# Graph attention kernel: probabilities split before the turn, and turned by transposing DMA transfers instead of TensorE

## The edit

The exponential's result is now split before it is turned: ScalarE copies it to f16 in natural order (p_high), GpSimd subtracts that copy (p_low, in place of VectorE's pT_low), and SyncE issues two transposing transfers for each tile, 128 x 768 f16 each (turn). TensorE's six transposes, their PSUM tile and ScalarE's copy out of it go; the sums' PSUM tile gets two buffers. In TensorE's list the sums of a tile (pv) come about a third of a step later, and so do VectorE's divisions; GpSimd's list is put in another order, with the bias sum of the next step (add_bv) before the last residual.

```diff
@@ -158,6 +158,8 @@
         NJ = HEADS // 2
         sc = a.sb("scores", [P, 2, NJ, P], F32)
         mx = a.sb("row_max", [P, 2, HEADS], F32)
+        pnh = a.sb("p_high", [P, 2, NJ, P], F16)
+        pnl = a.sb("p_low", [P, 2, NJ, P], F16)
         pth = a.sb("pT_high", [P, 2, NJ, P], F16)
         ptl = a.sb("pT_low", [P, 2, NJ, P], F16)
         rs = a.sb("row_rec", [P, 2, HEADS], F32)
@@ -167,11 +169,9 @@
         zT_ps = a.ps("zT_ps", [P, TOK])
         pr_ps = [a.ps(f"proj_ps{n}", [P, TOK]) for n in range(2)]
         s_ps = a.ps("score_ps", [P, 2 * 512])
-        p_ps = a.ps("pT_ps", [P, 2 * 512])
-        o_ps = a.ps("pv_ps", [P, 512])
+        o_ps = [a.ps(f"pv_ps{n}", [P, 512]) for n in range(2)]
         s3 = s_ps[:, 512 - KC * P:512 + KC * P].rearrange("p (j c) -> p j c", j=NJ)
-        p3 = p_ps[:, 0:NJ * P].rearrange("p (j c) -> p j c", j=NJ)
-        o3 = o_ps[:, 0:HEADS * VW].rearrange("p (h c) -> p h c", h=HEADS)
+        o3 = [o[:, 0:HEADS * VW].rearrange("p (h c) -> p h c", h=HEADS) for o in o_ps]
         sem = a.sem
...
@@ -215,9 +216,19 @@
                              adj_v[0]).then_inc(adj_in, 16)
             sp.dma_start(xin[:, 1], x_v[1]).then_inc(x_in[1], 16)
+            def turn(s, t):
+
+                reach(sp, pv_done, TILES * s.i + t - 1)
+                sp.wait_ge(pl_done, TILES * s.i + t + 1)
+                for to, of in ((pth, pnh), (ptl, pnl)):
+                    sp.dma_start_transpose(out=to[:, t % 2], in_=of[:, t % 2].rearrange("p j c -> p (j c)"))\
+                        .then_inc(pT_in[t % 2], 16)
+
             def body(s):
                 ahead, prev = s.plus(2), s.plus(-1)
+                if 0 <= s.b < STEPS:
+                    turn(s, 0)
                 if 0 <= s.b and ahead.b < STEPS:
                     sp.wait_ge(z_done, TILES * (s.i + 1))
@@ -229,9 +240,14 @@
                     for n in range(2):
                         sp.dma_start(adjb[n * NODES:(n + 1) * NODES, :].rearrange("q (g k) -> q g k", g=GPS),
                                      adj_v[ahead.i]).then_inc(adj_in, 16)
+                if 0 <= s.b < STEPS:
+                    turn(s, 1)
                 if prev.b >= 0:
                     sp.wait_ge(x1_done, TILES * (prev.i + 1))
                     sp.dma_start(x1_v[prev.i], x1b[:, prev.par]).then_inc(x1_out[prev.par], 16)
+                if 0 <= s.b < STEPS:
+                    turn(s, 2)
+                    turn(s, 3)
             all_steps(body, FIRST, LAST)
             for n in range(2):
@@ -278,6 +294,12 @@
                 g.tensor_tensor(sv, sv, mx[:, t % 2, :].unsqueeze(2).to_broadcast([P, HEADS, NODES]),
                                 ALU.subtract).then_inc(sub_done, 1)
+            def p_low(s, t):
+
+                pool.wait_ge(ph_done, TILES * s.i + t + 1)
+                reach(pool, pT_in[t % 2], PT * ((TILES * s.i + t) // 2))
+                g.tensor_tensor(pnl[:, t % 2], sc[:, t % 2], pnh[:, t % 2], ALU.subtract).then_inc(pl_done, 1)
+
             def residual(s, t):
                 pool.wait_ge(o_done, TILES * s.i + t + 1)
@@ -304,20 +326,27 @@
                 if main:
                     subtract(s, 0)
                 if tail:
-                    residual(prev, 2)
-                if main:
+                    p_low(prev, 3)
+                if main:
+                    p_low(s, 0)
                     subtract(s, 1)
                 if tail:
+                    residual(prev, 2)
+                if main:
+                    p_low(s, 1)
+                if tail:
                     residual(prev, 3)
-                if nx.b >= 1 and nx.b < STEPS:
-                    add_bv(nx)
                 if main:
                     subtract(s, 2)
                 if ah.b < STEPS:
                     ln(ah)
                 if main:
+                    p_low(s, 2)
+                    residual(s, 0)
                     subtract(s, 3)
-                    residual(s, 0)
+                if nx.b >= 1 and nx.b < STEPS:
+                    add_bv(nx)
+                if main:
                     residual(s, 1)
             pool.wait_ge(const_set, 2)
@@ -360,9 +389,10 @@
                 act.wait_ge(sub_done, TILES * s.i + t + 1)
                 s_.activation(sc[:, t % 2], sc[:, t % 2], ACT.Exp).then_inc(exp_done, 1)
-            def pT_high(s, t):
-                act.wait_ge(pT_done, TILES * s.i + t + 1)
-                s_.copy(pth[:, t % 2], p3).then_inc(pTh_done, 1)
+            def p_high(s, t):
+                act.wait_ge(exp_done, TILES * s.i + t + 1)
+                reach(act, pT_in[t % 2], PT * ((TILES * s.i + t) // 2))
+                s_.copy(pnh[:, t % 2], sc[:, t % 2]).then_inc(ph_done, 1)
             def body(s):
                 prev, nx, ah = s.plus(-1), s.plus(1), s.plus(2)
@@ -371,23 +401,20 @@
                 if turn:
                     zT_high(nx, 0)
                     zT_high(nx, 1)
-                if tail:
-                    pT_high(prev, 3)
                 if turn:
                     zT_high(nx, 2)
                 if main:
                     exp(s, 0)
+                    p_high(s, 0)
                 if proj:
                     proj_high(nx, 0)
                     proj_high(nx, 1)
                 if main:
-                    pT_high(s, 0)
                     exp(s, 1)
+                    p_high(s, 1)
                 if proj:
                     proj_high(nx, 2)
                     proj_high(nx, 3)
-                if main:
-                    pT_high(s, 1)
                 if proj:
                     proj_high(nx, 4)
                 if norm:
@@ -398,18 +425,18 @@
                     proj_high(nx, 5)
                 if main:
                     exp(s, 2)
+                    p_high(s, 2)
                 if proj:
                     proj_high(nx, 6)
                 if norm:
                     normalise(ah, 3)
                 if proj:
                     proj_high(nx, 7)
-                if main:
-                    pT_high(s, 2)
                 if proj:
                     proj_high(nx, 8)
                 if main:
                     exp(s, 3)
+                    p_high(s, 3)
                 if proj:
                     proj_high(nx, 9)
@@ -468,7 +495,7 @@
                 if t == 0:
                     dve.wait_ge(mask_done, s.i + 1)
-                reach(dve, pT_done, TILES * s.i + t - 1)
+                reach(dve, pl_done, TILES * s.i + t - 1)
                 m = mask[:, s.par, P * t:P * t + P].unsqueeze(1).to_broadcast([P, NJ, P])
                 v.scalar_tensor_tensor(out=sc[:, t % 2], in0=s3, scalar=sscale[:, 0:1], in1=m,
                                        op0=ALU.mult, op1=ALU.add).then_inc(s_evac, 1)
@@ -477,18 +504,14 @@
                 v.tensor_reduce(mx[:, t % 2, :], sc[:, t % 2].rearrange("p j (g k) -> p (j g) k", g=PER_TILE),
                                 AX_X, ALU.max).then_inc(mx_done, 1)
-            def pT_low(s, t):
-                dve.wait_ge(pTh_done, TILES * s.i + t + 1)
-                v.tensor_tensor(ptl[:, t % 2], p3, pth[:, t % 2], ALU.subtract).then_inc(pTl_done, 1)
-
             def divide(s, t):
                 dve.wait_ge(pv_done, TILES * s.i + t + 1)
-                v.reciprocal(rs[:, t % 2, :], o3[:, :, HD]).then_inc(rs_done, 1)
+                v.reciprocal(rs[:, t % 2, :], o3[t % 2][:, :, HD]).then_inc(rs_done, 1)
                 dve.wait_ge(rs_done, TILES * s.i + t + 1)
                 reach(dve, x1_done, TILES * s.i + t - 1)
-                v.tensor_tensor(on[:, t % 2, :].rearrange("p (h d) -> p h d", h=HEADS), o3[:, :, 0:HD],
+                v.tensor_tensor(on[:, t % 2, :].rearrange("p (h d) -> p h d", h=HEADS), o3[t % 2][:, :, 0:HD],
                                 rs[:, t % 2, :].unsqueeze(2).to_broadcast([P, HEADS, HD]),
                                 ALU.mult).then_inc(o_done, 1)
@@ -503,44 +526,36 @@
                 if turn:
                     zT_low(nx, 1)
                     zT_low(nx, 2)
+                if main:
+                    mask_scores(s, 1)
+                if proj:
+                    proj_low(nx, 0)
                 if tail:
-                    pT_low(prev, 3)
                     divide(prev, 2)
-                if main:
-                    mask_scores(s, 1)
+                if proj:
+                    proj_low(nx, 1)
+                if norm:
+                    stats(ah)
+                if proj:
+                    proj_low(nx, 2)
+                if main:
+                    mask_scores(s, 2)
                 if tail:
                     divide(prev, 3)
                 if proj:
-                    proj_low(nx, 0)
-                    proj_low(nx, 1)
-                if main:
-                    pT_low(s, 0)
-                if norm:
-                    stats(ah)
-                if proj:
-                    proj_low(nx, 2)
-                if main:
-                    mask_scores(s, 2)
-                if proj:
```

(117 more changed lines are left out.)

## What the kernel has to compute

```python
def gnn(x, adj, Wq, bq, Wk, bk, Wv, bv, beta):        # x: layer-normalised input, b = 128 graphs
    q, k, v = (split_heads(x @ W + b) for W, b in ((Wq, bq), (Wk, bk), (Wv, bv)))
    scores = einsum('bhqd,bhkd->bhqk', q, k) / sqrt(32)
    scores = scores + beta * adj[:, None]
    scores = where(adj[:, None] > 0, scores, -9e15)
    probs = softmax(scores, axis=-1)
    return merge_heads(einsum('bhqk,bhkd->bhqd', probs, v))

x = x + gnn(layernorm(x), adj, ...)
x = x + mix(x, ...)          # second phase: routed attention, third phase: the MLP; not touched here
```

## Baseline

| what | value |
|---|---|
| time, median of 3 runs | 1929.24 us (1927.69 to 1934.13) |
| profiled execution | 1933.25 us, its span 1931.5 us |
| first phase's steady steps | about 50 to 515 us of the span |
| busy from 250 to 290 us | TensorE 39.08, VectorE 29.80, ScalarE 20.75, GpSimd 22.70 of 40 us |
| granted TensorE clock, 250 to 290 us | 1.00 of full speed |
| VectorE, one tile or chunk | mask 1008 ns, row maximum 953 ns, low part of turned probabilities 952 ns, q and k low 739 and 748 ns, reciprocal 223 ns, division 557 ns |
| VectorE statistics of a step | 4 x 544 ns and 4 small ones, 2.5 us together |
| ScalarE, one tile or chunk | exponential 842 ns, high part of turned probabilities 800 ns, q or k high 687 ns |
| GpSimd, each | mask of a step 1583 + 1932 + 1265 ns, residual 997 ns, normalisation scalars of a step 1.8 us |
| transposing transfers of 128 x 384 f16 in the second phase | 2.4 us from issue to landing |

### One profiled run, no edit

The page is one execution under the profiler, slowest core; times in us unless marked ns, Lnnn a source line. Parts: engine busy times, 40 slices in busy tenths (PEclk is TensorE's granted clock), DMA queues, the critical chain, the costliest instruction groups (busy, mean ns, idle before and its releaser), DMA issues. The chain is left out here.

```text
span 1931.5 us, 50202 instructions
## 1 busy us (share of the span) xinstructions
PE 1776.9 (92%) x21550; PEld 1073.1 (56%) x21550; DVE 1223.5 (63%) x2547; ACT 723.1 (37%) x1210; POOL 408.3 (21%) x473
## 2 busy tenths in 40 slices
PE   5999999999945999999999958999999999999999
PEld 2666666666632566666666635555555555555554
DVE  5777777777747677777777637555555555555554
ACT  3454545455413434444444314222222222222221
POOL 3566666565530110101010000000000000000000
PEclk9999999999957999999999977999999999999999
DMA  3112121211042222223222042222222222222210
GB/s 106 57 44 76 46 74 46 74 46 58 35 136 56 49 85 65 85 67 84 67 83 55 30 150 70 69 68 68 68 69 67 72 81 74 65 65 65 66 33 33
DMA packets 195303, 130.84 MB, mean 68 GB/s; under 512 B 132131, under 2 KB 194598, under 8 KB 195110
## 3 DMA queue, kind: packets, MB, share of 16 engines
q1 hardware_dynamic: 195110, 128.00, 23.1%
HBM read 65.04 MB, written 37.75 MB: 53 GB/s over the span
## 5 line engine op out<-in xcount | busy, mean ns | idle before, releaser
L898 ACT ACTIVATE mlp_act<-mlp_u_ps,mlp_u_bias,mlp_u_scale 128x512 f32<-128x512 f32 x192 | 149.2, 777 | 500.8 <-PE mlp_u_ps L1075 500.8
L977 DVE TENSOR_SCALAR mlp_act_high<-mlp_act,mlp_act_scale 128x512 f16<-128x512 f32 x192 | 93.3, 486 | 337.4 <-ACT mlp_act L898 297.1
L1092 PE MATMUL mlp_y_ps<-mlp_w_high,mlp_act_high 128*128 128x384 f16 x768 | 250.4, 326 | 0.7 <-DVE mlp_w_low L969 0.7
L1093 PE MATMUL mlp_y_ps<-mlp_w_low,mlp_act_high 128*128 128x384 f16 x768 | 250.4, 326 | 0.0
L1094 PE MATMUL mlp_y_ps<-mlp_w_high,mlp_act_low 128*128 128x384 f16 x768 | 250.4, 326 | 0.0
L1073 PE MATMUL mlp_u_ps<-mlp_zT_high,mlp_w_high 128*128 128x512 f16 x576 | 219.6, 381 | 5.6 <-DVE mlp_w_low L1050 5.6
L1074 PE MATMUL mlp_u_ps<-mlp_zT_low,mlp_w_high 128*128 128x512 f16 x576 | 219.5, 381 | 0.0
L1075 PE MATMUL mlp_u_ps<-mlp_zT_high,mlp_w_low 128*128 128x512 f16 x576 | 219.3, 381 | 0.0
L979 DVE SCALAR_TENSOR_TENSOR mlp_act_low<-mlp_act,mlp_act_scale,mlp_act_high 128x512 f16<-128x512 f32 x192 | 144.2, 751 | 6.9
L851 POOL TENSOR_SCALAR mlp_minus_mean<-mlp_mean_var 128x4 f32<-128x4 f32 x16 | 3.7, 233 | 639.8 <-DVE mlp_mean_var L942 639.8
L278 POOL TENSOR_TENSOR gnn_scores<-gnn_scores,gnn_row_max 128x768 f32<-128x768 f32 x64 | 94.2, 1472 | 167.1 <-DVE gnn_row_max L477 167.1
(11 more groups left out here) (332 smaller groups left out, 4711.5 us busy)
## 6 DMA issues: line engine op xcount, KB each, us to landing
gnn_x_in<-in_x_dram SPq DMA_DIRECT2D x16, 768.0 KB, 4.5
x_dram<-gnn_x_out SPq DMA_DIRECT2D x16, 768.0 KB, 4.3
mix_x_in<-x_dram SPq DMA_DIRECT2D x16, 768.0 KB, 6.1
h_dram<-mix_h_out SPq DMA_DIRECT2D x16, 768.0 KB, 4.5
mlp_h_in<-h_dram SPq DMA_DIRECT2D x16, 768.0 KB, 4.7
mlp_x_in<-x_dram SPq DMA_DIRECT2D x16, 768.0 KB, 6.2
out_dram<-mlp_out SPq DMA_DIRECT2D x16, 768.0 KB, 3.6
mlp_w_staging<-in_L_ffn_W_dram SPq DMA_DIRECT2D x6, 768.0 KB, 9.8
```

The costliest lines, as they stand in the source:

```text
L898: s_.activation(act32[:, c % 2, :], u_ps[c % BANKS][:], ACT.Gelu, bias=ubias[:, c:c + 1], scale=us[:, 0:1]).then_inc(gelu_done, 1)
L1092: mm(y, ah[:, c % RING, tk], w2h[:, c, :], start=c == 0, stop=False)
L1093: mm(y, ah[:, c % RING, tk], w2l[:, c, :], start=False, stop=False)
```

## A guess before measuring

A loop of waits through GpSimd's order of work was to bound the step, adding 45 to 52 us over 15 steps, and the last step's drain some 4 us more. Forecast: 1979 us, slower by 50 us, range 1942 to 2025.

## On the chip

Change in run time: +8.6%.

| | before | after |
|---|---|---|
| time, median | 1930.72 us (1927.69 to 1934.13, 4 runs, one more than above) | 2096.86 us (2093.34 to 2100.29, 4 runs) |
| span of the profiled execution | 1931.5 us | 2091.2 us |
| a steady step (mean of 13) | 31.7 us | 43.1 us |
| TensorE busy in 250 to 290 us | 39.08 us | 31.02 us |

The changed kernel takes 1.086 times as long (95% interval 1.0833 to 1.0887): it is slower by 166 us.

The account below looks back on a forecast made before the run.

Parts of the forecast that it names:

- should fit in the slack before the sums: First phase: the new transposing transfers, 2.4 us for half this width in the next phase, should cost no time before the sums.
- the ring of waits: First phase's steady step: waits through GpSimd, VectorE and ScalarE close a loop of 34.6 to 35.2 us, 3 to 3.5 us longer.
- The split: GpSimd's new subtraction for each tile, four per step in the first phase: estimated at 1.5 to 1.8 us each.
- The drain: Last step of the first phase: some 4 us more, since each of its tiles now passes GpSimd and a transfer.
- 55.3 us of transposes: TensorE's busy time removed in the first phase; with nothing in its place, about 3 us a step, some 45 us overall.

## Review

### Why the prediction was wrong

The direction was right, and the size was not: 50 us of loss were forecast, at most 96, and 166 came.

**Main cause.** The load of x for the step after next stands behind the new turn of a step's first tile in SyncE's list, and so behind GpSimd's splits. Before, it went out as soon as the bias sum had freed its buffer (277.35 and 3.44 us), and VectorE read what it brought from 310.39 us on, almost a step later and without a wait:

```profile
277.35 3.44 POOL L293 TENSOR_TENSOR gnn_x_plus_bv<-gnn_x_in,gnn_bv_row 128x1536 f32<-128x1536 f32 x1
```

```profile
280.86 0.37 SPq L225 DMA_DIRECT2D gnn_x_in<-in_x_dram  x1
```

After, it was issued at 269.46 us, 5.4 us behind the end of the split that opened the way, and VectorE, whose statistics need it, stood still until 276.06: 7.35 us in that step and 109.5 us in all, where it had been 5.4 us. With the load alone put ahead of the last tile's turn, the kernel took 1993.1 us in place of 2096.86, and that wait fell to 10.4 us: 104 of the 166 us are the place of this load.

**The step that failed.** The prediction asked of the new transfers only whether the turned probabilities arrive in time ("should fit in the slack before the sums"). By and large they do: TensorE waited 13.3 us in all for them, 3.2 us of it in the first 690 us and the rest while the phase drains. What was not asked is what stands behind them in the list of the engine that issues them. Each turn holds SyncE's list until GpSimd has split its tile, and then for two issues of 1.2 to 1.3 us each. Both parts count: with plain copies of the same size, which hold it 0.5 to 0.6 us each, the kernel took 2043.82 us, and 62.6 us of the wait stayed. (With these the load also landed sooner, in 5.1 us in place of 6.3.) The load, listed behind, put VectorE's statistics late, and these were already a member of the ring of waits that the prediction had drawn up: there they stood with their 2.5 us of work, and a wait for x ahead of them was put at nothing. In the step that begins at 261 us it took 11.98 us from the end of the first split to the statistics, where with the load early it took 4.55 us; these 7.4 us are the difference of the two steps, 42.68 and 35.24 us.

The Trainium skill, in "DMA: Bandwidth & Descriptors", section "Anatomy of one DMA — SWDGE (gpsimd) path", states that DMA engines do not wait on semaphores and that a wait sits on the issuing sequencer before dispatch. The trace agrees with it for SyncE: between 250 and 340 us its queue waited four times, up to 12.0 us, for GpSimd's split before a turn, and the load came out 0.1 us after the issue ahead of it, while the load's own conditions had been met since the bias sum's end at 255.2 us (251.76 and 3.44).

**The ring through GpSimd's list.** The prediction had added up a ring of waits, each released by the one before, to 34.6 to 35.2 us for a step; with the measured split in its sum it is 34.9. With the load early, a step measured 35.1 us on average. The ring runs over the split that stands ahead of VectorE's second mask, over VectorE to the statistics and the third mask, over GpSimd's normalisation scalars to ScalarE's three normalisations, and back by exponential and high copy to the split of the third tile. In that kernel's trace its links stand as waits: VectorE's second mask 3.32 us for the split, GpSimd's residual 3.18 us for the division, ScalarE's normalisations 2.83 us for the scalars, GpSimd's split 4.18 us for the high copy. That it is a ring, and that ScalarE's order is in it, was tested: with the exponential ahead of the normalisations that split waited 1.01 us in place of 4.18, and the time fell from 1993.1 to 1954.44 us. So this step of the prediction held, and accounts for some 44 us of the steady steps; the remaining 104 came from the load.

**The terms.** The split was put at 1.5 to 1.8 us and measured 1.643. The drain was put at 4 us more and measured 4.2, from the last mask to the second phase's first statistic. What makes these 4.2 us up was not tried. Not in the sum was the step in which the pipeline fills, 7.9 us longer. The late load has a part in it: VectorE waits 5.0 us for x there, and from the mask ahead of them to the statistics it is 4.1 us more than before (22.8 against 18.8); the other 3.9 us lie between the statistics and the next mask (24.7 against 20.8). With the load early this step was still 47.9 us, but its own load was not among those moved: it went out at 56.97 us, right behind the first turn, and VectorE waited 4.9 us for it. To move that one too was not tried.

**Where the gain went.** TensorE was rid of 55.3 us of transposes and was then no longer the limit: of 40 us it was busy 31.02 where it had been busy 39.08. With the load early and the exponential ahead, a step was 32.2 us against 31.7 before, and TensorE was busy 36.4 of 40 us (250 to 290 us): still no gain from the transposes that it no longer makes. What sets that last step was not tried. In its trace the third tile's split still waits 1.01 us, behind a copy of ScalarE that had waited 1.26 us for a projection of TensorE.

**TensorE's clock.** It fell in the pauses: from 250 to 290 us 0.87 was granted in place of 1.00, and the first matmul of each three of the q and k projections took 451 ns on average in place of 389. But that follows from the waits and is not the main cause. The changed kernel in stretches around the late load (stretch, its us, then busy us of PE, PEld, DVE, ACT and POOL with counts, granted clock, DMA share, GB/s):

```profile
274.00:276.00 2.00, 0.00 (x0) 0.00 (x0) 0.00 (x0) 0.09 (x1) 0.00 (x0) 1.00 1.78 142
276.00:278.00 2.00, 0.00 (x0) 0.00 (x0) 1.94 (x4) 0.00 (x0) 0.00 (x0) 0.76 0.63 134
278.00:280.00 2.00, 0.80 (x2) 0.28 (x3) 1.87 (x6) 0.00 (x0) 0.00 (x0) 0.50 0.01 4
```

TensorE's last matmul ahead of the pause ends at 273.37 us and the next one starts at 279.20, after 5.83 us in which it waited for VectorE. The granted clock is full up to 276 us, 0.76 in the next two, and half, the lower of its two levels (1.2 GHz), when work comes back. With the load early it was 0.96 from 250 to 290 us, with nothing done to TensorE. And in that step no wait on the way from the load to the next step's first split is for TensorE: VectorE works from 276.06 us without a gap up to the division, GpSimd's residual waits for that, ScalarE's normalisations for GpSimd's scalars, and GpSimd's split for ScalarE's copy.

### What to carry to other kernels

A transfer that waits for an engine's result holds everything behind it in its queue's list, here a load that could have gone at 255.2 us until 269.46: when a turn moves from TensorE to transfers, look in that list for loads whose consumers stand in the ring of waits, and issue them ahead, as soon as their buffers are free. Work that is moved from the busiest engine to a less busy one cost here by its place in the other's in-order list, not by its share of busy time: GpSimd was busy 57% of the time before (22.70 of 40 us in the middle of the phase), and the splits, 6.6 us of a step, still closed a ring through its list that set a step of 35.1 us, with the load out of the way. Draw up the ring of waits over all lists, the issuing queue among them, before adding up the savings.

### What the runs showed of the hardware

A transposing transfer of 128 x 768 f16 held the issuing queue 1.23 us (high part) and 1.29 us (low part) in the median of the changed kernel, and up to 3.8 us; a plain copy of the same size held it 0.47 and 0.60 us, and up to 1.9 us. The transposing one landed 3.0 us (high part) and 2.8 us (low part) after its issue in the kernel with the load early and the exponential ahead, a plain copy 2.2 and 2.4 us in the kernel with plain copies. The Trainium skill, in "Advanced Engine Details and Errata", section "X-Bar Transpose (TRN2)", states that transposing DMAs are as fast as regular ones. For these transfers the runs show otherwise, and plain copies in their place took 53 us off the changed kernel.
